# Pseudo-inverse in 64x64 blocks per head in two array quarters, and normalisation factors spread by transposes

**Profile.** The page is one execution under the profiler, slowest core; times in us unless marked ns, Lnnn a source line. Parts: engine busy times, 40 slices in busy tenths (PEclk is TensorE's granted clock), DMA queues, the critical chain, the costliest instruction groups (busy, mean ns, idle before and its releaser), DMA issues.

```text
span 1877.1 us, 28041 instructions
## 1 busy us (share of the span) xinstructions
PE 1719.7 (92%) x8860; PEld 937.7 (50%) x8861; DVE 988.0 (53%) x2047; ACT 833.7 (44%) x1727; POOL 162.3 (9%) x153
## 2 busy tenths in 40 slices
PE   6698879999969994889999999999899999999997
PEld 3693655555458883523444444443354444444443
DVE  7551456634324443688787877774144333333332
ACT  4125323324325552425666666666623343433432
POOL 0000000000471425440000000000000000000000
PEclk9799999999989997858999999999979999999998
DMA  6000000005022321230101010102011111101111
GB/s 213 1 1 1 1 6 1 1 1 213 28 87 68 85 75 49 87 128 25 35 18 35 18 35 18 35 2 91 1 52 43 51 50 50 36 14 50 50 50 50
DMA packets 69328, 87.23 MB, mean 46 GB/s; under 512 B 9557, under 2 KB 51802, under 8 KB 68074
## 3 DMA queue, kind: packets, MB, share of 16 engines
q1 hardware_dynamic: 65138, 77.61, 12.9%
q0 software_dynamic: 4096, 8.40, 1.5%
HBM read 62.55 MB, written 23.23 MB: 46 GB/s over the span
## 4 chain that ended last, share of the span: by engine, by line
PE 83%; DVE 6%; POOL 3%; ACT 3%; issue 3%; DMA 1%; SPq 0%; DVEq 0%; ACTq 0%; POOLq 0%
PE high L1508 10%; PE low L1585 9%; PE low L1473 6%; PE low L1593 6%; PE high L1593 6%; PE low L1406 4%; PE high L1415 4%; PE high L1490 4%; PE high L1585 3%; PE low L1231 2%; DVE arena_c L938 2%; PE high L1321 2%; PE low L1490 2%; PE high L1516 2%; PE high L502 2%
## 5 line engine op out<-in xcount | busy, mean ns | idle before, releaser
L938 DVE TENSOR_REDUCE arena_c<-low 128x1 f32<-128x512 f32 (+3 forms) x640 | 351.0, 601 | 93.3 <-PE low L1473 70.0
L980 DVE TENSOR_TENSOR arena_b<-arena_b,arena_a 128x512 f32<-128x512 f32 x256 | 177.0, 692 | 263.3 <-ACT arena_b L1145 258.5
L1128 ACT ACTIVATE arena_c<-high 128x512 f32<-128x512 f32 (+3 forms) x426 | 212.7, 539 | 79.7 <-PE high L1490 42.1
L1473 PE MATMUL low<-arena_a 96*128 96x512 bf16 (+3 forms) x640 | 235.8, 377 | 9.0 <-DMA arena_a<-qk_parts 6.7
L1145 ACT ACTIVATE arena_b<-low,arena_b 128x512 f32<-128x512 f32 x192 | 132.0, 687 | 184.5 <-PE low L1585 184.5
L1585 PE MATMUL low<-xnT,arena_a 128*128 x384 | 196.0, 595 | 1.4 <-DVE arena_c L972 1.4
L1508 PE MATMUL high<-arena_c,arena_b 128*32 128x512 f32 (+3 forms) x1280 | 189.7, 540 | 1.2
L1128 ACT ACTIVATE arena_c<-low 128x512 f32<-128x512 f32 x214 | 115.5, 540 | 88.3 <-PE low L1493 65.2
L1490 PE MATMUL high<-arena_a 99*128 99x512 bf16 (+3 forms) x426 | 146.6, 350 | 4.5 <-ACT arena_c L1128 4.5
L1090 ACT ACTIVATE arena_b<-low,arena_b 128x128 f32<-128x128 f32 x320 | 91.5, 368 | 111.5 <-PE low L1406 111.5
L1473 PEld LDWEIGHTS low<-arena_a 96*128 96x128 bf16 x640 | 63.4, 99 | 154.8 <-DVE arena_c L938 104.4
(11 more groups left out here) (271 smaller groups left out, 2409.2 us busy)
## 6 DMA issues: line engine op xcount, KB each, us to landing
arena_a<-leaf_rows SPq DMA_DIRECT2D x10, 2048.0 KB, 9.2
arena_a<-in_w SPq DMA_DIRECT2D x4, 2048.0 KB, 18.5
qk_parts<-arena_b SPq DMA_DIRECT2D x16, 384.0 KB, 3.8
arena_a<-qk_parts SPq DMA_DIRECT2D x32, 192.0 KB
xbuf<-arena_b SPq DMA_DIRECT2D x2, 2560.0 KB, 21.6
arena_b<-xbuf SPq DMA_DIRECT2D x80, 64.0 KB, 1.8
ybuf<-arena_b SPq DMA_DIRECT2D x80, 64.0 KB
arena_a<-qk_parts SPq DMA_DIRECT2D x32, 128.0 KB
```

The lines of the kernel that those rows point to most:

```text
L938: nc.vector.tensor_reduce(pm[:, v % 2, qt, s:s + 1], bank[n % SB][:, 0:w], X, ALU.max).then_inc(s1_read, 1)
L980: nc.vector.tensor_tensor(h, h, pbc[:, s, k // KF, :], ALU.mult).then_inc(weighed, 1)
L1128: nc.scalar.activation(PT[n % WR][:, q0:CH], bank[SB + n % SB][:, q0:CH], ACT.Exp).then_inc(exp_done, 1)
L1473: last = nc.tensor.matmul(out[:, 0:w], QS[0:KS_ROWS, u % RING, qt * P:(qt + 1) * P], KS[0:KS_ROWS, u % RING, CH * s:CH * s + w], start=Tru ...
```

**Timings so far.**

| | before |
|---|---|
| profiled execution | 1879.0 us |
| its span | 1877.1 us |
| granted TensorE clock, mean | 0.954 |
| TensorE matmul busy | 1719.7 us (92%) |
| VectorE busy | 988.0 us (53%) |
| ScalarE busy | 833.7 us (44%) |
| GpSimd busy | 162.3 us (9%) |
| 73 to 142 us (pseudo-inverse): TensorE / VectorE / ScalarE busy | 68.9 / 34.8 / 13.5 us of 69, clock 0.96 |
| 13 to 51 us (first stage): TensorE / VectorE busy | 29.9 / 33.0 us of 38, clock 1.00 |
| 415 to 452 us (second normalisation): TensorE / VectorE busy | 35.2 / 12.7 us of 37, clock 1.00 |

**Reference program.**

```python
def _layernorm(x, axis=-1, eps=1e-05):
    m = jnp.mean(x, axis=axis, keepdims=True)
    v = jnp.var(x, axis=axis, keepdims=True)
    return (x - m) / jnp.sqrt(v + eps)
...
H, DH, M, ITERS = 8, 64, 64, 6
def _pinv(x, iters=ITERS):
    ax = jnp.abs(x)
    norm = jnp.max(ax.sum(-1)) * jnp.max(ax.sum(-2))
    z = jnp.swapaxes(x, -1, -2) / norm
    I = jnp.eye(x.shape[-1], dtype=x.dtype)
    for _ in range(iters):
        xz = x @ z
        z = 0.25 * z @ (13 * I - xz @ (15 * I - xz @ (7 * I - xz)))
    return z
...
attn2 = jax.nn.softmax(sim2, axis=-1)      # 2 batches x 8 heads, 64 x 64 each
out = attn1 @ _pinv(attn2) @ (attn3 @ v)
```

**Modification.** The 64x64 matrices of the two heads of a pair are no longer the diagonal blocks of one 128x128 matrix but lie one above the other: head j of the pair on partitions 64j to 64j+63, in 64 columns. Each product of a pair is issued as two 64x64 products, on rows and columns 0 to 63 and 64 to 127 of the array. The copies out of PSUM take 256 columns for a half instead of 512. A block-diagonal copy of the softmax (A) is still made for the transposes, beside a compact one (AC). The final product G is made in 64x64 blocks too and copied into a cleared block-diagonal matrix. In the normalisations the diagonals and the ones matmul give way to four transposes of the 1/sd column, read with a stride of zero over 128 columns. Hunks that only rename semaphores and tiles are left out.

```diff
@@ -152,20 +150,26 @@
 
         def block(i):
             return arena_b[:, i * BP * P:(i + 1) * BP * P].rearrange("p (g c) -> p g c", g=BP)
-        QL, KL, M3, M1, A, AT, Z0, Z1, ZT0, ZT1, XZT, U = (block(i) for i in range(12))
-        Z, ZT = [Z0, Z1], [ZT0, ZT1]
-        W, G = QL, KL
+
+        def pairs(i, half):
+            o = i * BP * P + half * BP * M
+            return arena_b[:, o:o + BP * M].rearrange("p (g c) -> p g c", g=BP)
+        QL, KL, M3, M1, A = (block(i) for i in range(5))
+        AT, AC = pairs(5, 0), pairs(5, 1)
+        Z, ZT = [pairs(6, 0), pairs(6, 1)], [pairs(8, 0), pairs(8, 1)]
+        XZT, WC = pairs(10, 0), pairs(10, 1)
+        T2, U = pairs(11, 0), pairs(11, 1)
+        G = KL
         P3 = arena_c[:, 0:2 * T].rearrange("p (s n) -> p s n", s=2)
         P3T = arena_c[:, 2 * T:4 * T].rearrange("p (s t c) -> p s t c", s=2, t=TB)
         P1 = arena_c[:, 0:2 * CH].rearrange("p (s h m) -> p s h m", s=2, h=H0)
         P1T = arena_c[:, 2 * CH:10 * CH].rearrange("p (s g c) -> p s g c", s=2, g=PR)
         OT = arena_c[:, 10 * CH:14 * CH].rearrange("p (g c) -> p g c", g=PR)
         wqkv = arena_b[:, 12 * BP * P:12 * BP * P + 1536]
-        wqT, wkT = Z1[:, 0:PR, :], ZT1[:, 0:PR, :]
+        wqT, wkT = (arena_b[:, i * BP * P:i * BP * P + PR * P].rearrange("p (g c) -> p g c", g=PR) for i in (7, 9))
         wout = arena_b[:, 13824:13824 + 512].rearrange("p (g d) -> p g d", g=PR)
         band = arena_b[:, 14336:14336 + H0 * CW].rearrange("p (h c) -> p h c", h=H0)
         xl = arena_b[:, 15616:15616 + P]
-        T2 = U.rearrange("p g c -> p (g c)")[:, 0:512].rearrange("p (g m) -> p g m", g=BP)
         mx2 = sb("mx2", [P, BP])
         s2 = sb("s2", [P, BP])
         r2 = sb("r2", [P, BP])
@@ -496,11 +500,13 @@
                                                 mean_col[:, :], start=True, stop=True)
                     done.then_inc(var_ready, 1)
                 if c >= 2:
-                    pe.wait_ge(diag_ready, i - 1)
+                    pe.wait_ge(rstd_ready, i - 1)
                     if i > 3:
                         pe.wait_ge(xn_ready, i - 3)
-                    nc.tensor.matmul(bank[4 + c % 2][:, :], ones_w[:, :], ln_xc[:, c % 2, :],
-                                     start=True, stop=True).then_inc(bc_ready, 1)
+                    for t in range(TC):
+                        done = nc.tensor.transpose(bank[4 + c % 2][:, t * P:(t + 1) * P],
+                                                   ln_sd[:, c % 2, t:t + 1].to_broadcast([P, P]), ident[:, :])
+                    done.then_inc(bc_ready, 1)
 
         def norm_act(act, n, first=0, last=NC + 1):
             for c in range(first, last):
@@ -514,7 +520,7 @@
                 if c > 0:
                     act.wait_ge(var_ready, i)
                     if i > 2:
-                        act.wait_ge(diag_ready, i - 2)
+                        act.wait_ge(bc_ready, i - 2)
                     nc.scalar.activation(ln_sd[:, (c - 1) % 2, :], bank[2 + (c - 1) % 2][:, 0:TC], ACT.Sqrt,
                                          bias=eps[:, :]).then_inc(sd_ready, 1)
 
@@ -524,14 +530,7 @@
                 if c < NC:
                     s = c % 2
                     dve.wait_ge(sd_ready, i + 1)
-                    nc.vector.reciprocal(ln_sd[:, s, :], ln_sd[:, s, :]).then_inc(dve_step, 1)
-                    step[0] += 1
-                    dve.wait_ge(dve_step, step[0])
-                    if i >= 2:
-                        dve.wait_ge(bc_ready, i - 1)
-                    nc.vector.tensor_tensor(ln_xc[:, s, :].rearrange("p (t c) -> p t c", t=TC),
-                                            ident[:, :].unsqueeze(1).to_broadcast([P, TC, P]),
-                                            ln_sd[:, s, :].unsqueeze(2).to_broadcast([P, TC, P]), ALU.mult).then_inc(diag_ready, 1)
+                    nc.vector.reciprocal(ln_sd[:, s, :], ln_sd[:, s, :]).then_inc(rstd_ready, 1)
                 if c > 0:
                     x = xnT[:, (c - 1) * CH:c * CH]
                     dve.wait_ge(bc_ready, i)
@@ -627,10 +625,10 @@
                 r = slice(64 * j, 64 * j + 64)
                 last = nc.vector.tensor_tensor(A[r, :, r], T2[r, :, :], r2[r, :].unsqueeze(2).to_broadcast([64, BP, 64]), ALU.mult)
             last.then_inc(a_ready, 1)
-
-            dve.wait_ge(a_ready, 1)
-            nc.vector.tensor_reduce(nsum[:, 0:BP], A, X, ALU.add, apply_absolute_value=True)
-            dve.wait_ge(at_copied, 2)
+            then(nc.vector.tensor_tensor(AC, T2, r2[:, :].unsqueeze(2).to_broadcast([P, BP, M]), ALU.mult))
+
+            nc.vector.tensor_reduce(nsum[:, 0:BP], AC, X, ALU.add, apply_absolute_value=True)
+            dve.wait_ge(at_copied, 4)
             then(nc.vector.tensor_reduce(nsum[:, BP:2 * BP], AT, X, ALU.add, apply_absolute_value=True))
             nc.vector.tensor_reduce(nmax[:, :], nsum[:, :].rearrange("p (k g) -> p k g", k=2), X, ALU.max).then_inc(nmax_ready, 1)
             dve.wait_ge(nall_ready, 1)
@@ -639,7 +637,7 @@
             for k in range(2):
                 g = slice(k * PR, (k + 1) * PR)
                 nc.vector.tensor_scalar(Z[0][:, g, :], AT[:, g, :], nrm[:, 1:2], None, ALU.mult).then_inc(z_ready, 1)
-                nc.vector.tensor_scalar(ZT[0][:, g, :], A[:, g, :], nrm[:, 1:2], None, ALU.mult).then_inc(zt_ready, 1)
+                nc.vector.tensor_scalar(ZT[0][:, g, :], AC[:, g, :], nrm[:, 1:2], None, ALU.mult).then_inc(zt_ready, 1)
 
             for it in range(ITERS):
                 for stage in range(3):
@@ -647,17 +645,17 @@
                         g = slice(k * PR, (k + 1) * PR)
 
                         dve.wait_ge(pinv_mm, pinv_count(it, stage, k))
-                        src = bank[[0, 4, 0][stage] + k][:, :].rearrange("p (g c) -> p g c", g=PR)
+                        src = bank[[0, 4, 0][stage] + k][:, 0:PR * M].rearrange("p (g c) -> p g c", g=PR)
                         nc.vector.scalar_tensor_tensor(U[:, g, :], src, -1.0,
-                                                       idk[:, stage, :].unsqueeze(1).to_broadcast([P, PR, P]),
+                                                       idk[:, stage, :].unsqueeze(1).to_broadcast([P, PR, M]),
                                                        ALU.mult, ALU.add).then_inc(u_ready, 1)
                 for k in range(2):
                     g = slice(k * PR, (k + 1) * PR)
                     dve.wait_ge(pinv_mm, pinv_count(it, 3, k))
-                    src = bank[4 + k][:, :].rearrange("p (g c) -> p g c", g=PR)
+                    src = bank[4 + k][:, 0:PR * M].rearrange("p (g c) -> p g c", g=PR)
                     nc.vector.tensor_scalar(Z[(it + 1) % 2][:, g, :], src, 0.25, None, ALU.mult).then_inc(z_ready, 1)
 
-            then(nc.vector.memset(W, 0.0))
+            nc.vector.memset(G, 0.0)
             for i in range(BP + 2):
                 if i < BP:
                     for c in range(CB):
@@ -682,12 +680,15 @@
                     dve.wait_ge(w3_ready, k + 1)
                     for j in range(2):
                         r = slice(64 * j, 64 * j + 64)
-                        last = nc.vector.tensor_scalar(W[r, k, r], bank[6 + k % 2][r, r], r3[r, k:k + 1], None, ALU.mult)
+                        last = nc.vector.tensor_scalar(WC[r, k, :], bank[6 + k % 2][r, r], r3[r, k:k + 1], None, ALU.mult)
                     last.then_inc(w_ready, 1)
             for k in range(2):
                 dve.wait_ge(g_mm, k + 1)
-                nc.vector.tensor_copy(G[:, k * PR:(k + 1) * PR, :],
-                                      bank[6 + k][:, :].rearrange("p (g c) -> p g c", g=PR)).then_inc(g_copied, 1)
+                for j in range(2):
+                    r = slice(64 * j, 64 * j + 64)
+                    last = nc.vector.tensor_copy(G[r, k * PR:(k + 1) * PR, r],
+                                                 bank[6 + k][r, 0:PR * M].rearrange("p (g c) -> p g c", g=PR))
+                last.then_inc(g_copied, 1)
 
             def soft1(t):
                 s = t % 2
@@ -1014,17 +1015,19 @@
             nc.scalar.activation(T2, T2, ACT.Exp).then_inc(e2_ready, 1)
             act.wait_ge(at_ready, 2)
             for k in range(2):
-                nc.scalar.copy(AT[:, k * PR:(k + 1) * PR, :],
-                               bank[k][:, :].rearrange("p (g c) -> p g c", g=PR)).then_inc(at_copied, 1)
+                for j in range(2):
+                    r = slice(64 * j, 64 * j + 64)
+                    nc.scalar.copy(AT[r, k * PR:(k + 1) * PR, :],
+                                   bank[k][r, :].rearrange("p (g c) -> p g c", g=PR)[:, :, r]).then_inc(at_copied, 1)
             for it in range(ITERS):
                 for k in range(2):
                     g = slice(k * PR, (k + 1) * PR)
                     act.wait_ge(pinv_mm, 12 * it + 2 + k + 1)
-                    nc.scalar.copy(XZT[:, g, :], bank[2 + k][:, :].rearrange("p (g c) -> p g c", g=PR)).then_inc(xzt_ready, 1)
```

(27 more changed lines are left out.)

**Forecast.** TensorE was taken to bound the kernel where the change acts. From 1880.6 us, 27 (inverse), 12 (normalisations) and 2 us (small terms) were subtracted, giving 1840, rounded to 1842 us; range 1828 to 1866 us.

**Outcome.** Change in run time: -2.6%.

The changed kernel takes 1831.6 us (median of four runs, 1829.72 to 1836.48) against 1880.2 us (1876.39 to 1882.05): a ratio of 0.9742, 95% interval 0.9725 to 0.9758. It is 48.6 us faster; the spans of the two profiled executions differ by 49.2 us.

The account below looks back on a forecast made before the run.

Parts of the forecast that it names:

- The inverse: Pseudo-inverse: 64-column records overlap in two quarters, about 30 ns each; an estimated 6.6 us an iteration, 27 us less in all.
- The smaller inverse term: Pseudo-inverse: if 64-column weight loads run in turn, a block costs 0.8 us and the gain shrinks to about 8 us.
- The copies: Pseudo-inverse: VectorE's copies fall from 692 ns to some 0.4 us and no longer hide fully, causing short waits.
- The normalisations: Four normalisations: TensorE sets most of the 32 chunks; transposes replacing the broadcast matmul save 0.4 us each, 12 us less.
- The small terms: Around the iteration: smaller copies, the final product and extra scaling of the compact blocks, about 2 us less together.
- The rounding up to 1842 us: Whole kernel: the summed 1840 us was raised to 1842 us for some lost overlap.
- The way to slower: Pseudo-inverse: quarters don't overlap, 576 more records at 115 ns add 66 us, giving 1933 us; slower by over 0.2%: 0.04.

**Why the prediction was right in the inverse and short in the sum.**

**The inverse: right, and the main cause.** The prediction took most of its gain from products that shrink to 64x64 and run side by side in two quarters of the array; it said 30 ns a record, 0.48 us a block of four pairs, 6.6 us an iteration and 27 us in all. Measured were 29 ns, 0.47 us, 6.37 us and 29.0 us (the stretch fell from 69.0 to 40.0 us). With the inverse changed alone the kernel took 1850.3 us against 1879.8. The main cause of the outcome is that records of the two quarters run beside each other: with all products in one quarter a record took 106.7 ns at a granted clock of 0.50, an estimated 53 ns at full clock, and the kernel took 1921.4 us; with the same products ordered by quarter in runs of four it took 37 ns in the unbroken piece and the kernel 1844.5 us; alternating, 29 ns and 1831.6 us. The smaller products alone bring little, as there are twice as many: at 53 ns without overlap a block of 16 records would take 0.85 us, where the 8 larger ones took 0.92. By this estimate an iteration falls from 11.08 to 10.24 us by the smaller products and from there to 6.37 us by the overlap, so that some 23 of the 29 us are the overlap's.

The evidence for it was in the profile of before: the convolution's matmuls, two column groups side by side, ran at 63 ns a record though up to 160 columns wide. That showed columns only, not rows; that a quarter with other rows behaves alike was an inference, and it held.

The Trainium skill, "TensorE: Matmul & The Clock Gate", Part 3 on packing small matmuls, says that matmuls in different row and column groups run concurrently; the runs agree. The Trainium skill, "TensorEngine Tiling (Array Packing)", Gotcha 1, says that different row tiles write to different PSUM banks and cannot use the same one simultaneously. Here the two quarters of a pair's product write to one bank, on partitions 0 to 63 and 64 to 127, and 29 ns a record against 53 in one quarter show that they overlap all the same; for this layout the measurement decides.

**The smaller inverse term (weight loads in turn, 8 us in place of 27): did not come about.** The prediction feared that the loads of 64 weight columns would follow each other at half of 99 ns. At 29 ns a record they don't: the loads of the two quarters overlap as the matmuls do, and in the trace they too start in pairs, 5 to 7 ns apart.

**The copies: right.** VectorE's copies out of PSUM were said to fall to some 0.4 us and to be no longer hidden entirely; they take 0.42 us, and two per iteration stand in the chain, about 1.0 us of 6.37.

**The normalisations: too small, and in part for other reasons.** The step that failed is "TensorE sets most of the 32 chunks: at 0.4 us, 12 us less". The changed normalisations alone made the kernel 15.0 us faster (1864.8 us). The prediction's own lines gave 0.53 us a chunk (0.97 for the ones matmul, 0.44 for four transposes), and it named no reason for taking 0.4. Where TensorE sets the pace a chunk gave 0.47 us (3.50 to 3.03 us in the second normalisation). 32 times 0.47 is 15.0 too, but that is luck: the four stretches gave 4.0, 3.1, 2.4 and 5.6 us.

In the first normalisation, where the embedding is made too, two engines were near the limit. Before the change TensorE stood in the chain of waits from 23.45 to 38.47 us, 3.47 us a chunk while the embedding's own matmuls were among them:

```profile
27.08 0.97 PE high L502 x2
...
30.55 0.97 PE high L502 x2
```

With the ones matmul gone but the diagonals still built, though unused, VectorE took its place at 3.65 us a chunk (25.51 to 29.16 us) and 3.7 of the 4.0 us were lost. So there the builds had to go too; the prediction had counted these only where a stage starts. In the fourth normalisation two of the ones matmuls ran at half the clock and took 1.92 and 1.91 us instead of 0.97; the transposes in their place took 0.96 and 0.95. The first of the two, before and after:

```profile
1382.54 1.92 PE high L502 x2
```
```profile
1334.72 0.96 PE high L507 x4
```

These two chunks gave 1.9 of the 5.6 us and the other six at 0.48 us an estimated 2.9; the last 0.8 us are not accounted for.

**The small terms: the number about right, by luck.** "About 2 us" for smaller copies, extra scaling and the final product stand against 1.3 and 1.8 us in the stretches before and behind the inverse. Most of that goes with the granted clock. Behind the inverse the final product itself went from 2.8 to 2.5 us, and 1.6 of the 1.8 us lie in the start of the third softmax, whose code did not change: 12.2 us at a granted clock of 0.72 before, 10.6 us at 0.84 after, and 12.0 us at 0.72 with only the normalisations changed. Before and after (us; busy us and instructions of TensorE, its weight loads, VectorE, ScalarE and GpSimd; granted clock, DMA share, GB/s):

```profile
180.80:193.00 12.20, 8.71 (x30) 5.19 (x29) 4.60 (x9) 3.85 (x10) 0.00 (x0) 0.72 0.00 0
```
```profile
146.40:157.00 10.60, 7.11 (x29) 4.63 (x28) 4.54 (x9) 3.85 (x10) 0.00 (x0) 0.84 0.01 2
```

In the set-up the piece with the products of the projection weights took 6.7 us at a granted clock of 0.53 before and 5.1 us at 0.69 after, again with unchanged code; with only the normalisations changed they took 5.3 us, and the set-up fell by 1.1 us without any 64x64 block. The routing-to-gather stretch gave 1.6 us more, which the prediction did not have; it was 277.1 to 281.4 us in other kernels with the same code, so no cause is claimed.

**The rounding up to 1842 us "for some lost overlap": wrong.** No overlap was lost. The terms as predicted gave 1840 us; 2 us more from the inverse, 3 from the normalisations, 1 from the small terms and 1.6 from the untouched routing, together with the 2 us of rounding, make up nearly all of the distance to 1831.6 us.

**The way to slower (records keep their spacing, 1933 us): did not come about, but lies near.** A record's spacing was 106.7 ns when all 64x64 products lay in one quarter, because they could not overlap and because the clock stayed at half; that kernel took 1921.4 us. Without overlap but at the full clock an iteration would take 10.24 us, by the estimate above, and the kernel some 23 us more than the changed one, near 1855 us. So the missing overlap alone would still have left it faster than before; only with the low clock on top was that kernel slower.

**What to carry to other kernels.**

Block-diagonal matrices of two 64x64 blocks were better laid one above the other and multiplied in two quarters of the array, with neighbours in the instruction stream in different quarters: the order alone was worth 9 us here. A factor that is one number per partition can be spread as columns by transposes of a zero-stride view instead of a matmul with ones, which saves both the ones matmul and the build of the diagonals; which of the two savings counts depends on the stage. A gain of 1 or 2 us in a stretch proves nothing until its granted clock before and after has been compared: two such gains here came in code that had not changed. To size such a change, ask stage by stage which engine sets the pace and at which clock, and read the spacing of records from unbroken pieces of the chain, not their durations.

**What the runs showed of the hardware.**

- **A TensorE that is busy without a break need not be granted its full clock.** With all products in one 64x64 quarter the granted clock was 0.50 for the 110 us from 80 to 190 us, with TensorE busy for all 110; with two quarters in use, the same number of records per block had 1.00 from 80 to 107 us (alternating) and from 80 to 118 us (in runs of four products). What the clock goes by was not tested further.
- **Records of two quarters start in pairs.** With neighbours in different quarters every second record started 5 to 7 ns after the one before it and a pair every 58 to 59 ns, at a granted clock of 1.00; the 128x128 records of before started mostly every 111 to 112 ns.
- **Overlap reaches over more than the nearest neighbour.** In runs of eight records per quarter, 6 of the 16 records of a block started 4 to 6 ns after the one before, where only 2 have a program neighbour in the other quarter; the others came mostly 54 ns after it, and the average was 36 to 37 ns. The trace doesn't name a record's quarter, so how they were matched is not shown.
- **A clock once low is paid for in unchanged code.** The kernel that only turned the order of the products round, four in one quarter and then four in the other, took 133.9 us for unchanged work after the inverse at 0.92, 4.3 us more than the changed kernel at 1.00; the one with the old normalisations and the new inverse ran its second normalisation at 0.85, and that stretch took 192.4 us instead of 186.7. Why the clock was lower there was not settled.
